# A four-layer graph network on one core: batched norm statistics, one add moved to TensorE, and stream ticks dealt out anew

### What does this kernel compute?

```python
edge_index = jnp.stack([src, dst])
deg = jnp.maximum(segment_sum(ones, dst, 50000), 1.0)
h = relu(layernorm(x)); x = x + L0(h)   # 4 x: elu(mean_of_sources @ W_rel + b + X @ W_root)
h = relu(layernorm(x)); x = x + L1(h)   # 3 graph convolutions with sigmoids, then a linear layer
h = relu(layernorm(x)); x = x + L2(h)   # edge MLP, mean by dst, node MLP; L2 itself returns h + upd
h = relu(layernorm(x)); x = x + L3(h)   # 10 hops: h = (sum over edges of (h*norm)[src]) * norm * 0.9 + h0 * 0.1
return x

def _layernorm(x, axis=-1, eps=1e-05):
    return (x - mean(x)) / sqrt(var(x) + eps)
```

### What was edited?

The statistics of all four norms of a tick stay in one tile as `bn_stats` leaves them (count, mean and count times variance of the even and of the odd elements). Sixteen `bn_aggr` and one addition of eps become six operations on VectorE over all of them. The normed row of stage D is added by an identity matmul into the sum of the node MLP, in place of a VectorE addition. The edge pass has one stream tick for six, the layer passes 20 for 21, the hops 62 for 56.

```diff
-        add("L_ag", k, "dve", 0.37 * len(on), ("L_nm", p), *((st + "_st", k) for st in "ACDE"))
-        add("L_ve", k, "dve", 0.16, ("L_ag", k))
+        add("L_ag", k, "dve", 0.4, ("L_nm", p), ("L_ve", p), *((st + "_st", k) for st in "ACDE"))
+        add("L_ve", k, "dve", 0.45, ("L_ag", k))
...
-            add("D_xn", k, "act", 1.65, ("L_nm", k), ("D_xa", p), ("D_w7", p))
+            add("D_xn", k, "act", 1.65, ("L_nm", k), ("D_t", p), ("D_w7", p))
...
-            add("D_t", k, "pe", 0.5, ("D_xn", k), ("D_xa", p))
+            add("D_t", k, "pe", 0.5, ("D_xn", k), ("D_x", p))
...
-            add("D_ra", k, "act", 0.6, ("D_na", k), ("D_x", p))
+            add("D_ra", k, "act", 0.6, ("D_na", k), ("D_up", p))
...
-            add("D_up", k, "pe", 1.75, ("D_rb", k))
+            add("D_up", k, "pe", 2.6, ("D_rb", k))
...
-            add("D_xa", k, "dve", 0.69, ("D_tx", k))
-            add("D_x", k, "dve", 0.69, ("D_xa", k), ("E_o", k), ("E_xn", k))
+            add("D_x", k, "dve", 0.69, ("D_tx", k), ("E_o", k), ("E_xn", k))
...
-    product("D_up", [w["wn2"][:, k, :] for k in range(2)], [b["D_n"][:, k, :] for k in range(2)], ("D_rb", 0))
+    product("D_up", [w["ident"][:], *(w["wn2"][:, k, :] for k in range(2))],
+            [b["D_h"][:], *(b["D_n"][:, k, :] for k in range(2))], ("D_rb", 0))
...
-        for st in on:
-            for t in range(TPC):
-                ins = dve.bn_aggr(b[st + "_mv"][:, t, :], b[st + "_st"][:, t, :])
-        s.steps.mark("L_ag", ins)
+        s.wait(dve, "L_ve", k - 1)
+        even, odd = b["L_st"][:, :, 0:3], b["L_st"][:, :, 3:6]
+        dve.tensor_tensor(b["L_dif"][:], even[:, :, 1], odd[:, :, 1], ALU.subtract).then_inc(s.parted, 1)
+        dve.tensor_tensor(b["L_sum"][:], even[:, :, 1], odd[:, :, 1], ALU.add)
+        s.steps.mark("L_ag", dve.tensor_tensor(b["L_dev"][:], even[:, :, 2], odd[:, :, 2], ALU.add))

     def add_eps(k):
+        n = 3 * (k - s.ticks.start)
+        dve.wait_ge(s.parted, n + 1)
+        dve.tensor_tensor(b["L_dd"][:], b["L_dif"][:], b["L_dif"][:], ALU.mult).then_inc(s.parted, 1)
         s.wait(dve, "L_ag", k)
-        s.steps.mark("L_ve", dve.tensor_scalar(b["L_ve"][:], b["L_mv"][:, :, 1], EPS, None, ALU.add))
+        dve.wait_ge(s.parted, n + 2)
+        dve.scalar_tensor_tensor(out=b["L_dev"][:], in0=b["L_dd"][:], scalar=0.25 * D, in1=b["L_dev"][:],
+                                 op0=ALU.mult, op1=ALU.add).then_inc(s.parted, 1)
+        dve.wait_ge(s.parted, n + 3)
+        s.steps.mark("L_ve", dve.tensor_scalar(b["L_ve"][:], b["L_dev"][:], 1.0 / D, EPS, ALU.mult, ALU.add))
...
-            out=b["L_nm"][:], in0=b["L_mv"][:, :, 0], scalar=-1.0, in1=b["L_rs"][:], op0=ALU.mult, op1=ALU.mult))
+            out=b["L_nm"][:], in0=b["L_sum"][:], scalar=-0.5, in1=b["L_rs"][:], op0=ALU.mult, op1=ALU.mult))
...
-    simple("D_xa", lambda j: dve.tensor_tensor(b["D_n"][:, 0, :], b["D_xn"][:], s.ps["D"][:], ALU.add), ("D_tx", 0))
-    simple("D_x", lambda j: dve.tensor_tensor(b["D_out"][j][:], b["C_out"][j][:], b["D_n"][:, 0, :], ALU.add),
-           ("D_xa", 0), ("E_o", 0), ("E_xn", 0))
+    simple("D_x", lambda j: dve.tensor_tensor(b["D_out"][j][:], s.ps["D"][:], b["C_out"][j][:], ALU.add),
+           ("D_tx", 0), ("E_o", 0), ("E_xn", 0))
...
-TICKS = [32, 21, 15, 6, 56]
+TICKS = [32, 20, 15, 1, 62]
```

More of the change, by code:

```diff
@@ L304, in stream_tiles @@
     b["C_s"], b["C_u"] = sb("all_C_s", [P, P], F32), sb("all_C_u", [P, P], F32)
-    b["L_mv"] = sb("all_L_mv", [P, 4 * TPC, 2], F32)
-    for n in ("L_ve", "L_sq", "L_rs", "L_nm"):
+    b["L_st"] = sb("all_L_st", [P, 4 * TPC, 6], F32)
+    for n in ("L_sum", "L_dif", "L_dev", "L_dd", "L_ve", "L_sq", "L_rs", "L_nm"):
         b[n] = sb("all_" + n, [P, 4 * TPC], F32)
@@ L309, in stream_tiles @@
         mine = slice(k * TPC, (k + 1) * TPC)
-        b[s + "_st"], b[s + "_mv"] = sb(f"all_{s}_st", [P, TPC, 6], F32), b["L_mv"][:, mine, :]
+        b[s + "_st"] = b["L_st"][:, mine, :]
         b[s + "_rs"], b[s + "_nm"] = b["L_rs"][:, mine], b["L_nm"][:, mine]
@@ L326, in __init__ @@
         self.stored = ctx.sem(f"{name}_all_stored")
+        self.parted = ctx.sem(f"{name}_all_parted")
         self.tap_stored, self.tap = {}, {}
@@ L598, in stream_tensor @@
     turn("C_tx", b["C_h"], ("C_s3", 0))
-    turn("D_t", b["D_xn"], ("D_xn", 0), ("D_xa", 1))
+    turn("D_t", b["D_xn"], ("D_xn", 0), ("D_x", 1))
     product("D_na", [w["wn1"][:, 0, 0:P]], [b["D_h"][:]], ("D_h", 0))
     product("D_nb", [w["wn1"][:, 0, P:2 * P]], [b["D_h"][:]], ("D_ra", 0))
-    product("D_up", [w["wn2"][:, k, :] for k in range(2)], [b["D_n"][:, k, :] for k in range(2)], ("D_rb", 0))
+    product("D_up", [w["ident"][:], *(w["wn2"][:, k, :] for k in range(2))],
+            [b["D_h"][:], *(b["D_n"][:, k, :] for k in range(2))], ("D_rb", 0))
     turn("D_tx", b["D_h"], ("D_u", 0))
@@ L654, in stream_scalar @@
     normalise("C", b["B_out"], "C_t")
-    normalise("D", b["C_out"], "D_xa", "w7")
+    normalise("D", b["C_out"], "D_t", "w7")
     normalise("E", b["D_out"], None, "w8")
@@ L675, in stream_scalar @@
     step("D_h", b["D_h"][:], ACT.Relu, ("D_t", 0))
-    step("D_ra", b["D_n"][:, 0, :], ACT.Relu, ("D_na", 0), ("D_x", 1), bias=w["bn1"][:, 0:1])
+    step("D_ra", b["D_n"][:, 0, :], ACT.Relu, ("D_na", 0), ("D_up", 1), bias=w["bn1"][:, 0:1])
     step("D_rb", b["D_n"][:, 1, :], ACT.Relu, ("D_nb", 0), bias=w["bn1"][:, 1:2])
@@ L1311, in follow @@
                 steps.mark("fw", dve.tensor_tensor(g["follows"][:, 1:NE], bc[:, 1:NE], bc[:, 0:NE - 1], ALU.is_equal))
-            dve.memset(stream.b["L_mv"][:], 1.0)
+            dve.memset(stream.b["L_st"][:], 1.0)
             dve.memset(src_r[:], 0)
@@ L1659, in _ @@
             dve.memset(carry[3][:], 0.0).then_inc(zeroed, 1)
-            dve.memset(stream.b["L_mv"][:], 1.0).then_inc(zeroed, 1)
+            dve.memset(stream.b["L_st"][:], 1.0).then_inc(zeroed, 1)
             dve.wait_ge(zeroed, 2)
```

### What does the profiler show before the change?

The page is one execution under the profiler, slowest core; times in us unless marked ns, Lnnn a source line. Parts: engine busy times, 40 slices in busy tenths (PEclk is TensorE's granted clock), DMA queues, the critical chain, the costliest instruction groups (busy, mean ns, idle before and its releaser), DMA issues. The chain is left out here.

```text
span 4160.4 us, 54651 instructions
## 1 busy us (share of the span) xinstructions
PE 3117.0 (75%) x14310; PEld 1853.0 (45%) x14310; DVE 3054.2 (73%) x10792; ACT 2534.3 (61%) x5181; POOL 2516.1 (60%) x2398
## 2 busy tenths in 40 slices
PE   5788887568898887677849998767777777777630
PEld 1445544335555554345524443444444444444420
DVE  6787877866777776778765544878888888888850
ACT  1577876598777755666836654656566656656500
POOL 2688641287676685777523320766766676677776
PEclk9899998789999997889879999888888988989855
DMA  2234434334454452123323321333333333333321
GB/s 77 69 110 105 123 104 163 106 104 148 146 160 146 137 167 72 52 54 113 127 66 101 102 88 56 123 105 110 121 107 110 111 116 104 114 118 109 106 81 41
DMA packets 277352, 444.23 MB, mean 107 GB/s; under 512 B 68134, under 2 KB 105176, under 8 KB 276787
## 3 DMA queue, kind: packets, MB, share of 16 engines
q1 hardware_dynamic: 204850, 321.10, 23.0%
q0 software_dynamic: 72192, 119.64, 10.7%
HBM read 222.39 MB, written 219.37 MB: 106 GB/s over the span
## 5 line engine op out<-in xcount | busy, mean ns | idle before, releaser
L2260 POOL DMA_INDIRECT hop_V<-hop_table,g_row x980 | 997.9, 1018 | 433.3 <-issue 321.7
L1499 POOL DMA_INDIRECT layer_V<-table,g_row x294 | 303.0, 1030 | 143.2 <-issue 86.3
L1795 POOL DMA_INDIRECT gcn_V<-table,g_row x294 | 306.7, 1043 | 119.5 <-issue 97.6
L2308 DVE TENSOR_TENSOR_SCAN hop_agg<-g_follows,hop_agg,hop_ps 128x512 f32<-128x512 uint8 x250 | 317.7, 1271 | 70.0 <-PE hop_ps L2283 69.5
L2321 DVE SCALAR_TENSOR_TENSOR hop_rows<-hop_ps,g_mix,YT 128x128 f32<-128x128 f32 x1000 | 278.4, 341 | 76.7 <-PE hop_ps L2283 76.2
L642 ACT ACTIVATE all_A_xn<-all_A_x,all_L_nm,all_L_rs 128x128 f32<-128x128 f32 x492 | 202.0, 483 | 173.0 <-DVE all_L_nm L723 171.0
L2283 PE MATMUL hop_ps<-w_ident,hop_V 128*128 128x128 f32 x1000 | 183.1, 314 | 156.0 <-DMA hop_V<-hop_table,g_row 155.5
L2283 PE MATMUL hop_ps<-w_ident,hop_agg 128*128 128x128 f32 x1000 | 191.7, 325 | 88.8 <-DVE hop_agg L2308 88.2
L2283 PEld LDWEIGHTS hop_ps<-w_ident,hop_V 128*128 128x128 f32 x1000 | 130.7, 159 | 227.4 <-DMA hop_V<-hop_table,g_row 206.7
L642 ACT ACTIVATE all_D_xn<-all_C_out,all_L_nm,all_L_rs 128x128 f32<-128x128 f32 x492 | 201.4, 483 | 18.1 <-DVE all_L_nm L723 18.1
L2283 PEld LDWEIGHTS hop_ps<-w_ident,hop_agg 128*128 128x128 f32 x1000 | 139.0, 166 | 163.2 <-DVE hop_agg L2308 144.5
(11 more groups left out here) (540 smaller groups left out, 9700.8 us busy)
## 6 DMA issues: line engine op xcount, KB each, us to landing
hop_table<-hop_rows SPq DMA_DIRECT2D x225, 256.0 KB
layer_mean<-mean SPq DMA_DIRECT2D x100, 256.0 KB
all_A_x<-in_x SPq DMA_DIRECT2D x98, 256.0 KB
out<-all_E_o SPq DMA_DIRECT2D x98, 256.0 KB
table<-pre_all_tap SPq DMA_DIRECT2D x75, 256.0 KB
table<-layer_em SPq DMA_DIRECT2D x75, 256.0 KB
hop_V<-hop_table,g_row POOLq DMA_INDIRECT x980
hop_table<-pre_all_tap SPq DMA_DIRECT2D x50, 256.0 KB
```

Source lines behind the costliest of these rows:

```text
L1499: pool.indirect_dma_start(V[q % LV][:, t * D:(t + 1) * D], None, T[l], bass.IndirectOffsetOnAxis(index[:, k:k + 1], 0), bounds_check=slots ...
L1795: pool.indirect_dma_start(V[q % GV][:, t * HG:(t + 1) * HG], None, T[4 + p], bass.IndirectOffsetOnAxis(g["row"][:, k:k + 1], 0), bounds_ch ...
L2260: pool.indirect_dma_start(V[q % HV][:, t * D:(t + 1) * D], None, table(p), bass.IndirectOffsetOnAxis(g["row"][:, k:k + 1], 0), bounds_chec ...
L2308: steps.mark("run", dve.tensor_tensor_scan(agg[q % HA][:], follows[:, span_of(q % NCH)], bank(q)[:], before, ALU.mult, ALU.add))
```

### What were the times without the change?

| what | us |
|---|---|
| median of 3 runs | 4164.9 (4159.43 to 4166.71) |
| profiled execution: its own time, its span | 4162.68, 4160.4 |
| TensorE, VectorE, ScalarE, GpSimd busy in the whole span | 3117.0, 3054.2, 2534.3, 2516.1 |
| edge pass: first gather; hops: first gather | 2127.3; 2601.5 |
| last hop gather begins, stream's last output store issued | 4021.4, 4002.8 |
| first and last scatter begin | 4022.7, 4147.7 |

### Faster or slower?

The kernel now needs 2.7% less time.

The changed kernel takes 4049.3 us (4046.9 to 4053.3) where the one before took 4164.0 us in the same comparison: a ratio of 0.9728, with a 95% interval from 0.9715 to 0.9742, so 114.6 us less by the medians. The profiled execution took 4053.3 us, its span is 4051.5 us.

A forecast was written before the change was run, and what follows sets the result against it. The prediction took TensorE to bound the edge pass and GpSimd to pace the hops. From 4165 us it took 60 off the edge pass, added 12 in the hops and took 13 off elsewhere: about 4104 us, range 4075 to 4150.

The forecast's parts named there:

- Edge pass: Edge pass, bound by TensorE: five ticks fewer, at about 12 us of busy time each, take about 60 us off.
- Hops: Hops, paced by GpSimd: six more ticks and 62 identity products make engines fuller and lengthen them by about 12 us.
- The 2 us a tick: VectorE, each tick: sixteen aggregations and an addition go, five small operations come, about 2 us less.
- The other phases: Outside edge pass and hops: TensorE gains 0.85 us a tick, VectorE loses 2 us, one layer tick fewer; 13 us off.
- The way to the other side: Hops: a tick may keep its 25 us, 62 end 151 us later than 56; about 4223 us, slower given 0.08.

### Why was the prediction right about the edge pass and wrong about the sum?

The kernel took 4049 us where 4104 us, with a range from 4075 to 4150, were forecast. The direction was right, and the gain of 115 us is nearly twice the 61 us of the sum. Two things made most of the gain: five stream ticks fewer in the edge pass, which became 60 us shorter, and another static order of the instructions, which comes of two numbers that the scheduler is told and is worth 43 us in the whole change.

**Edge pass: right.** The forecast was that TensorE bounds it and that five ticks fewer take about 60 us off. It went from 474.2 to 414.1 us. The new dealing of the ticks alone took 66 us off, 13 us a tick where 12 were forecast. The rest of the change gives 5 to 6 us of it back (5.3 us with the moved addition alone and six ticks in the pass, 5.7 us with addition and norms on top of the dealing, with one tick), for a reason that stays open. That forecast and measurement both come to 60 us is thus in part luck.

**Hops: near in size, wrong in reason.** The forecast was 12 us more, because six more ticks and the identity products make the engines fuller (TensorE by some 140 us), while 2 us less VectorE in each tick pay for its share; and the stream's last store was to come before the last gather, with 20 us to spare. The hops took 6.5 us more, and none of that is of this kind. From first to last gather they are 0.7 us longer; the rest is GpSimd's wait of 6.1 us for the stream's last store, which was issued 18.6 us ahead of the last gather before and 4.3 us behind it after, so the time to spare was used up. TensorE was busy for 81 us more, not 140.

The 2 us a tick were added up from records that overlap. Sixteen aggregations of 147 ns hold VectorE for 1.07 us in the timeline, about 1.2 us with the addition of eps, and the six operations in their place for about 0.95 us. So a tick lost about 0.85 us, of which some 0.6 us is the moved addition (in the trace before, one starts at 2088.96 us and the next operation at 2089.54 us). The Trainium skill, "Perfetto Trace Analysis", section "Optimizing Scalar/DVE Operations", says of the fixed data-access overhead of such operations that the profiled latency is about twice the engine-busy time, since the write-acknowledgement half overlaps with the next instruction. The trace agrees for the aggregations, with 148 ns recorded and 67 ns from one to the next; the larger addition has 674 ns recorded.

With the new dealing alone the hops took 52 us more, and in the whole change with only the scheduler's old durations for the norms 27 us more; GpSimd's waits for the stores between hops were 168.6 and 155.6 us there, 129.4 us in the whole change and about 128 us before. Much of what kept the hops at 6.5 us is thus the order of the work.

**The other phases: the step that failed.** The forecast took 13 us off for all phases ahead of the edge pass, by weighing 0.85 us more of TensorE, taken as 80 to 90% busy, against 2 us less of VectorE in a tick. They lost 55 us. In the trace before TensorE is busy for 76, 83 and 70% of prelude, layers and convolutions, so the weight on its side holds for the layers alone, and VectorE's 2 us are about 0.85. Above all the sum has no term for the two changed numbers `0.4` and `0.45` in the diff. They are what the scheduler is told of the norms, 0.85 us in all in place of 2.01 us (0.37 for each of five stages, and 0.16), and it makes the order of every engine from them. With only these two numbers changed in the kernel before, and every operation as it was, it took 4131.3 us, ratio 0.9915 (0.9891 to 0.9939), and the same three phases lost 31 us. With the batched operations and the old numbers, and every other instruction in the order of before, it took 4162.6 us, ratio 0.9998 (0.9988 to 1.0007).

In the whole change the two numbers are worth 43 us (4092.3 against 4049.3 us), most of the 55 us by which the forecast was off: 16 us in these three phases and 20 us in the hops by the profiled executions. That the change without them ends 12 us from the forecast is luck, since two terms miss against each other: the three phases are 39 us shorter there, where 13 were forecast, and the hops 27 us longer, where 12 were. Of those 39 us, the new dealing alone took 17 us off the three phases, by its one tick less in the layers, and the moved addition alone took 17 us off them; how the parts add up was not separated.

What the order does shows at the end of the convolution passes. Told that VectorE has 2 us of norms in each tick, where the trace shows 1.2 us, the scheduler let the last ticks run late, behind the last gather and into a chain of scans on VectorE; told 0.85 us, it placed them earlier. There the way from the last gather to the next phase fell from 86.8 to 68.3 us with the same operations, 3 us of it in the chain of scans and 15 us ahead of it. The part of the phase up to the last gather became 10 us longer, so the phase lost 9 us in all. In the prelude, which lost 17 us by the same two numbers, no single place was isolated. No run told the scheduler the 1.2 us of the trace, so whether the order is better because the estimate is nearer the truth, because it is smaller, or by chance, stays open.

**The way to the other side** was a tick in the hops that keeps its 25 us, for 4223 us. Nothing like that came about: even with the operations of a tick as before, 62 ticks made the hops 52 us longer, and the kernel took 4131.4 us.

**What each part is worth.** By ratio, the dealing alone is worth 0.9%, the norms with their new durations 0.9%, the moved addition 0.8%; norms and addition together 1.35%, all three 2.7%. The dealing is worth more on top of the other two (4108.7 to 4049.3 us) than alone, because the hops then take six more ticks for 20 us and not for 52. For the moved addition it stays open how much is VectorE's freed time and how much the order: with the scheduler told the old sums it gained 0.33% (0.21 to 0.46%) of its 0.8%. A third candidate is TensorE's granted clock, which no run separates: its mean over the span was 0.868 to 0.878 in the runs of the kernel before beside it, and about 0.89 with the moved addition under either set of durations.

The same page of the Trainium skill, "Perfetto Trace Analysis", says under "Identifying the Most-Contended Engine" to optimize the most-contended engine first, which for VectorE is judged by its occupancy and for TensorE by other measures than its matmul busy share. In the edge pass TensorE was busy for 98% of the middle, and the five ticks taken off it came back in full (66 us by the dealing alone). In the hops VectorE was the busiest at 84%, and there the runs do not bear the rule out: 46 us less of its busy time over the whole span, 16 of them in the hops, was worth nothing (ratio 0.9998) while the order stayed as it was.

### What carries over to other kernels?

Where a static order is made from estimated durations, a changed estimate is a change to the kernel: look for such numbers in a diff, and time them alone before crediting the operations beside them. Compare each estimate with how long the operation holds its engine in the timeline, start to start; the mean of a record was twice that for the small operations here. That the truest estimate gives the best order is not shown. Work that a later phase waits for needs its time to spare checked again after a change: here 18.6 us were used up. And work that moves between phases has two prices, one where it leaves a full engine, and one where it arrives, which depends on how well the order there hides it.

### What had not been expected of the hardware

Small VectorE operations overlap by more than half: records of 148 ns follow each other every 67 ns, so sixteen take 1.07 us. Three independent operations on 128x16 elements started 0.10 us apart, with records of 0.18 us; one that needs the result of the operation just before it started 0.26 to 0.28 us after that one. Those two steps of a dependent chain, 0.54 us, cost as much as eight aggregations, which is why six operations in place of seventeen saved only about 0.25 us a tick where they stand in a row.
